# One fifth of the attention's scores is turned by a DMA transpose instead of being computed a second time

### What does this kernel compute?

```python
def _layernorm(x): ...                 # mean and variance over the last axis
def attention(xn, Wq, bq, Wk, bk, Wv, bv):   # 16 heads of 64, query i attends keys |i-j| <= 256
    q = (xn @ Wq.T + bq) / 8
    k = xn @ Wk.T + bk
    v = xn @ Wv.T + bv
    return softmax(band(q @ k.T)) @ v
x = x + _layernorm(attention(_layernorm(x), ...))
h = relu(_layernorm(x) @ W1 + b1)            # W1: 1024 x 4096
x = x + _layernorm(h @ W2 + b2)              # W2: 4096 x 1024
```

### What was edited?

A unit has four T steps instead of five. The blocks of the last query tile with its first four key tiles are taken straight from the S buffer by ScalarE (step R: two exponentials of 512 columns, with the row's own negative maximum as the bias), masked by GpSimd, and turned by one DMA transpose of 128 x 1,024 values to where the product with V reads them. The remaining 16 blocks of a head are packed anew into four T steps.

The S and T steps lose their fixed PSUM buffers. Unit u's S steps are in buffer u mod 2, and unit u's T steps are in the other, which is that of unit u+1's S steps: T begins after step R of unit u+1, and the S steps of unit u+3 after the last exponential of unit u.

In a unit the S steps now come in another order (the four blocks of the diagonal's end first). In the list of TensorE, S and T steps are set at points where the two lanes are level, and most S and T steps are 0.85 to 0.88 of a slot apart instead of one. V's evacuation goes from VectorE (with the bias) to ScalarE (without), and GpSimd adds the bias to the context of each unit, after the product. There are two context buffers instead of three. The early sums of attention and input start every 45 slots instead of 35; pieces of W1 and W2 are loaded somewhat later and farther apart.

```diff
+BLOCKS = (((2, 0), (2, 1), (2, 2), (0, 0)), ((7, 3), (4, 0), (4, 1), (4, 2)), ((1, 0), (1, 1), (5, 1), (5, 2)),
+          ((3, 0), (3, 1), (3, 2), (6, 2)))
+PLACE = {block: (p, i) for p, blocks in enumerate(BLOCKS) for i, block in enumerate(blocks)}
+PLACE.update({(3 + i, 3): (4, i) for i in range(4)})
...
+def scores_at(u, p):
+    if u <= STEADY:
+        return 5 * u - 8 + p
+    if u == STEADY + 1:
+        return 5 * u - 9 + p + (0.83, 0.67, 0.5, 0.33, 0)[p]
+    return 5 * u - 9 + p + (0.25, 0.4, 0.25, 0.12, 0)[p]
+
+
+def turned_at(u, p):
...
+    return 5 * u + (2.401, 3.251, 4.121, 4.95)[p]
...
-    at_a, at_b = 1, pairs // 2
+    at_a, at_b = 9, 18
...
+            at = joint(scores_at(u, p))
+            line += [(at, 0, ("S", u, p)), (at + 0.08, 3, ("M", u, p))]
+        line.append((scores_at(u, 4) + 0.85, 3, ("R", u)))
...
+            at = joint(turned_at(u, p))
+            line += [(at, 0, ("T", u, p)), (at + 0.08, 3, ("X", u, p))]
...
+        line.append((scores_at(u, 4) + 2, 5, ("pd", u)))
...
-    for s, piece in ((311, 0), (314, 2), (last, 1), (last, 3)):
+    for s, piece in ((318, 0), (last, 2), (last, 1), (last, 3)):
         extra[s].append(("w2l", piece))
...
-    ps_S = ps[:, 0:1024]
-    ps_T = ps[:, 1024:2048]
+    ps_A = [ps[:, 0:1024], ps[:, 1024:2048]]
...
+                    if u >= 3:
+                        pe.wait_ge(s_ex, turned_no(u - 3, 3))
...
+                if p == 0 and u + 1 < NU:
+                    pe.wait_ge(s_row, u + 2)
+                for i, (_, qi) in enumerate(BLOCKS[p]):
...
+            elif kind == "R":
+                u = it[1]
+                if u >= 2:
+                    a.wait_ge(s_pd[u % 2], 16 * (u // 2))
+                for hd in range(2):
+                    half = slice(512 * hd, 512 * hd + 512)
+                    at = 24 * (u % 2) + 22 + hd
+                    row = a.activation(pd[u % 2][:, half], ps_A[u % 2][:, half], ACT.Exp,
+                                       bias=neg[:, at:at + 1])._wait_ge(s_neg, u + 1)
+                row.then_inc(s_row, 1)
...
+                a.copy(slot[:, 520 * hv:520 * hv + 520].rearrange("p (h d) -> p h d", d=65)[:, :, 0:64],
+                       ps_J[use[name] % 3].rearrange("p (h d) -> p h d", d=64))._wait_ge(
+                    s_pj, filled[name]).then_inc(s_ja, 1)
...
+            ctx = cx[u % 2][:].rearrange("p (q c) -> p q c", q=4)
+            g.tensor_tensor(ctx, ctx, bv[:, 128 * j:128 * j + 128].unsqueeze(1).to_broadcast([128, 4, 128]),
+                            op=ALU.add)._wait_ge(s_cx, 2 * u + 2).then_inc(s_cb, 1)
...
+                sp.dma_start_transpose(rows_T[u % 3].rearrange("p (c t) -> p c t", c=8), pd[u % 2][:])._wait_ge(
+                    s_rm, u + 1).then_inc(s_pd[u % 2], 16)
```

More of the change, by code:

```diff
@@ L216, in fill @@
 def fill():
-    where, ends = {}, {}
+    timed, ends, joints = [], {}, []
     k0 = 0
@@ L223, in fill @@
         total = max(sum(cost for cost, _ in seq) for seq in full)
-        timed = []
+        starts = [[0], [0]]
+        for lane, seq in enumerate(full):
+            for cost, _ in seq:
+                starts[lane].append(starts[lane][-1] + cost)
+        for a in starts[0]:
+            b = min(starts[1], key=lambda b: abs(b - a))
+            if abs(b - a) < 0.08:
+                joints.append(s0 + min(slots - 0.01, min(a, b) * slots / total) - 1e-4)
         for lane, seq in enumerate(full):
@@ L228, in fill @@
                 if item:
-                    timed.append((at, lane, item))
+                    timed.append((s0 + min(slots - 0.01, at * slots / total), lane, item))
+                    if item[0] in ("h", "mh") or item[0] == "vh" and item[3:] == (3, 7):
+                        ends[item[:3] if item[0] == "vh" else item[:2]] = timed[-1][0]
                 at += cost
[L231 to L235, removed]
@@ L236, in fill @@
-    return where, ends
+    return timed, ends, joints
+def scores_at(u, p):
[5 more added lines that the diff above has]
+def turned_at(u, p):
+    if u == NU - 1:
+        return 5 * u + (1.6, 2.5, 3.4, 4.3)[p]
+    if u < STEADY - 1:
+        return 5 * u + (2.7, 3.6, 4.5, 5.4)[p]
+    if u == STEADY - 1:
+        return 5 * u + (2.5, 3.4, 4.3, 5.15)[p]
+    return 5 * u + (2.401, 3.251, 4.121, 4.95)[p]
@@ L245, with joint @@
-SUM_FIRST = 55
+SUM = (("lc", -2), ("a0", 3), ("lx2", 8), ("a1", 8), ("aa", 9), ("am", 16), ("x0", 18), ("x1", 23), ("st", 26),
+       ("b0", 28), ("b1", 33), ("ba", 34), ("bn", 41))
+SUM_FIRST = 58
 def slot_order():
     first, last = -8, 5 * NU
[L250 to L260, removed]
+    timed, ends, joints = fill()
+    def joint(at):
+        return min(joints, key=lambda x: abs(x - at))
+    extra = {s: [] for s in range(first, last + 2)}
+    line = [(at, 1 + lane, item) for at, lane, item in timed]
+    for u in range(NU):
+        for p in range(5):
+            at = joint(scores_at(u, p))
+            line += [(at, 0, ("S", u, p)), (at + 0.08, 3, ("M", u, p))]
+        line.append((scores_at(u, 4) + 0.85, 3, ("R", u)))
+        for p in range(4):
+            at = joint(turned_at(u, p))
+            line += [(at, 0, ("T", u, p)), (at + 0.08, 3, ("X", u, p))]
+        line.append(((ends["vh", u - 2, 0] + 0.15) if u >= 2 else ends["mh", u] + 0.1, 4, ("mc", u)))
+        if u < NU - 1:
+            for hd in range(2):
+                line.append((ends["vh", u, hd] + 0.1, 4, ("cx", u, hd)))
+        line.append((scores_at(u, 4) + 2, 5, ("pd", u)))
+    line.append((-1.9, 6, ("tr", 7)))
+    for k, name in enumerate(STREAM[:-3]):
+        line.append((ends["h", k] + 0.005, 5, ("ev", name)))
@@ L277, in slot_order @@
         elif g == NGRP - 1:
-            stats = [(198 + 5 * i, 199 + 5 * i) for i in range(4)]
+            stats = [(196 + 5 * i, 199 + 5 * i) for i in range(4)]
             norms = (205, 215)
@@ L315, in slot_order @@
             extra[at[quarter]].append(("w1", piece, quarter))
-    for s, piece in ((311, 0), (314, 2), (last, 1), (last, 3)):
+    for s, piece in ((318, 0), (last, 2), (last, 1), (last, 3)):
         extra[s].append(("w2l", piece))
[L318 to L346, removed]
+    for s in range(first, last + 2):
+        line += [(s + 0.5, 6, item) for item in extra[s]]
+    order = [item for _, _, item in sorted(line, key=lambda x: x[:2])]
     tail = [("h", i // 8, i % 8, 0) for i in range(8 * len(STREAM) - 8 - LAG, 8 * len(STREAM) - 8)]
@@ L429, in build_program @@
     ident = place("ident_sb", [128, 128], BF16)
-    masks = place("masks_sb", [128, 512], BF16)
+    masks = place("masks_sb", [128, 1024], BF16)
     bk = place("bk_sb", [128, 8], F32)
@@ L434, in build_program @@
     b1 = place("b1_sb", [128, 32], F32)
+    pd = [place(f"pd_sb{i}", [128, E], BF16, top + 2048 * i) for i in range(2)]
     b2 = place("b2_sb", [128, E], F32)
@@ L466, in build_program @@
     pT = [place("pT_sb0", [128, 5120], BF16, r2 + 32768), place("pT_sb1", [128, 5120], BF16, r5)]
-    cx = [place(f"cx_sb{i}", [128, 512], F32, r2 + 43008 + 2048 * i) for i in range(3)]
+    cx = [place(f"cx_sb{i}", [128, 512], F32, r2 + 43008 + 2048 * i) for i in range(2)]
+    row_sb = place("row_sb", [128, E], BF16, r2 + 47104)
     xe = [place(f"xe_sb{i}", [128, E], F32, r2 + 32768 + 4096 * i) for i in range(4)]
@@ L543, in build_program @@
     s_T = sem("scoresT_filled")
+    s_row = sem("row_exp_done")
+    s_rm = sem("row_masked")
+    s_pd = [sem(f"row_turned{i}") for i in range(2)]
     s_ex = sem("exp_done")
@@ L548, in build_program @@
     s_cx = sem("ctx_scaled")
-    s_cd = [sem(f"ctx_stored{i}") for i in range(3)]
+    s_cd = [sem(f"ctx_stored{i}") for i in range(2)]
     s_w1 = [sem(f"w1_loaded{i}") for i in range(8)]
@@ L591, in build_program @@
     emptied = {}
-    n_a = n_v = 0
+    n_a = 0
     for it in order:
[L594 to L597, removed]
+        if it[0] == "ev":
             n_a += 1
@@ L625, in pair_no, with prob_cols, turned_no @@
         return 5 * u + p + 1
+    rows_T = [pT[0][:, 4096:5120], pT[1][:, 4096:5120], row_sb[:]]
+    def prob_cols(u, hd, qi, t):
+        pair, i = PLACE[t, qi]
+        if pair == 4:
+            return rows_T[u % 3][:, 512 * hd + 128 * i:512 * hd + 128 * i + 128]
+        return pT[u % 2][:, (2 * pair + hd) * 512 + 128 * i:(2 * pair + hd) * 512 + 128 * i + 128]
+    def turned_no(u, p):
+        return 4 * u + p + 1
     def prep_no(s, k):
@@ L709, in tensor_program @@
                                                                          ("q", g + 1, j))))
-                if p < 4:
-                    skip = first_key(g, p) - p
-                    work = [(4 * g + p, run) for run in ring_runs(4 * g + p + skip, 4 - skip)]
+                    if u >= 3:
+                        pe.wait_ge(s_ex, turned_no(u - 3, 3))
+                if p > 0:
+                    skip = first_key(g, p - 1) - (p - 1)
+                    work = [(4 * g + p - 1, run) for run in ring_runs(4 * g + p - 1 + skip, 4 - skip)]
                 else:
```

(73 more changed lines are left out.)

78 lines of the change are left out of this document (39 added, 39 removed).

### Where does the old version spend its time?

How to read it: one execution, slowest core, us unless ns; L and a number is a source line. 1 busy time by engine, 2 the same in 40 slices (tenths; PEclk the granted TensorE clock), 3 DMA queues, 4 the chain that set the end, 5 groups by cost and what they waited for, 6 DMA issues and landing times.

```text
span 1560.3 us, 40202 instructions; the slowest of 8 cores (1557.3 to 1560.3 us)
## 1 busy us (share of the span) xinstructions
PE 1537.5 (99%) x17576; PEld 934.8 (60%) x17656; DVE 926.9 (59%) x1571; ACT 684.2 (44%) x1002; POOL 393.7 (25%) x570
## 2 busy tenths in 40 slices
PE   7999999999999999999999999999999999999998
PEld 5676877878788888874444444444444444444444
DVE  5678999999999887744553353453452543542323
ACT  4566677777788766662232131231231231221211
POOL 2344555655555667660000000000000000000000
PEclk9999999999999999999999999999999999999999
DMA  9644444544454656778634144233343251332002
GB/s 191 140 114 93 94 100 114 114 100 114 100 121 86 141 93 88 114 153 267 182 108 123 66 135 108 84 119 105 99 126 89 95 149 56 120 95 82 27 16 79
DMA packets 137534, 171.75 MB, mean 110 GB/s; under 512 B 70160, under 2 KB 103184, under 8 KB 135056
## 3 DMA queue, kind: packets, MB, share of 16 engines
q1 hardware_dynamic: 127536, 141.90, 32.4%
q0 software_dynamic: 9824, 27.27, 11.4%
HBM read 126.15 MB, written 58.72 MB: 118 GB/s over the span
## 4 chain that ended last, share of the span: by engine, by line
PE 98%; ACT 1%; DMA 1%; issue 1%; DVE 0%; SPq 0%; ACTq 0%
PE ps L884 27%; PE ps L858 26%; PE ps L840 21%; PE ps L809 8%; PE ps L771 5%; PE ps L759 5%; PE ps L720 4%; PE ps L876 1%; DMA xe_sb<-x 1%; PE ps L827 0%; ACT xnT_sb L1100 0%; DVE neg_sb L969 0%; ACT xn_sb L1095 0%; PE ps L744 0%; PE ps L788 0%
## 5 line engine op out<-in xcount | busy, mean ns | idle before, releaser
L858 PE MATMUL ps<-x2T_sb,w_sb 128*128 128x512 bf16 x1850 | 406.5, 379 | 2.0
L1106 ACT ACTIVATE pT_sb<-ps 128x1024 bf16<-128x1024 f32 x320 | 327.5, 1023 | 169.3 <-PE ps L771 165.4
L1199 POOL TENSOR_TENSOR pT_sb<-pT_sb,masks_sb 128x512 bf16<-128x512 bf16 (+1 forms) x320 | 308.5, 964 | 228.6 <-ACT pT_sb L1106 227.6
L969 DVE TENSOR_REDUCE neg_sb<-ps 128x2 f32<-128x1024 f32 (+2 forms) x256 | 305.8, 1195 | 60.5 <-PE ps L720 57.3
L858 PEld LDWEIGHTS ps<-x2T_sb,w_sb 128*128 128x128 bf16 x1888 | 184.7, 98 | 222.5
L840 PE MATMUL ps<-wv_sb,xnT_sb 64*128 64x512 bf16 x1088 | 278.0, 376 | 0.8 <-ACT qT_sb L1132 0.4
L840 PE MATMUL ps<-xnT_sb,wk_sb 64*128 64x512 bf16 (+1 forms) x1104 | 278.2, 367 | 0.0
L840 PE MATMUL ps<-xnT_sb,wq_sb 64*128 64x512 bf16 (+1 forms) x1104 | 270.6, 354 | 0.0
L884 PE MATMUL ps<-w2a_sb,hb_sb 128*128 128x512 bf16 x970 | 217.8, 379 | 1.2
L809 PE MATMUL ps<-v_sb,pT_sb 64*128 64x65 bf16 x4944 | 201.3, 190 | 0.6 <-issue 0.5
L1030 DVE TENSOR_TENSOR f_sb<-ps,b_sb 128x1024 f32<-128x1024 f32 x31 | 38.0, 1224 | 274.5 <-PE ps L884 274.5
(11 more groups left out here) (108 smaller groups left out, 1680.7 us busy)
## 6 DMA issues: line engine op xcount, KB each, us to landing
x_sb<-x SPq DMA_DIRECT2D x62, 512.0 KB, 4.8
ctx<-cx_sb SPq DMA_DIRECT2D x64, 256.0 KB, 3.0
xo_sb<-x SPq DMA_DIRECT2D x32, 512.0 KB, 4.2
o<-f_sb SPq DMA_DIRECT2D x31, 512.0 KB, 2.9
cl_sb<-ctx SPq DMA_DIRECT2D x28, 512.0 KB, 4.1
x<-x_sb SPq DMA_DIRECT2D x28, 512.0 KB, 5.1
w2b<-w POOLq DMA_DIRECT2D x64, 128.0 KB, 3.2
w_sb<-w POOLq DMA_DIRECT2D x32, 256.0 KB, 5.2
```

Of the source, the lines that this page charges most:

```text
L858: mm = pe.matmul(ps_h[n % 4], w1[:, ci * 1024 + e8 * 128:ci * 1024 + e8 * 128 + 128], x2T[:, e8 * 512:e8 * 512 + 512], start=(e8 == 0), st ...
L969: v.reduce_max(nb[:, 2 * p:2 * p + 2], ps_S.rearrange("p (h k) -> p h k", h=2)[:, :, 0:n], axis=AX, negate=True)._wait_ge(s_S, pair_no(u, ...
L1106: a.activation(pT[u % 2][:, 1024 * p:1024 * p + 1024], ps_T, ACT.Exp)._wait_ge(s_T, pair_no(u, p)).then_inc(s_ex, 1)
L1199: g.tensor_tensor(part, part, mask, op=ALU.mult)._wait_ge(s_ex, pair_no(u, p)).then_inc(s_mk, 1)
```

### How fast was the old version?

| what | value |
|---|---|
| time, median of 3 runs | 1563.5 us (1563.0 to 1564.94) |
| the profiled execution: its time, its span | 1561.91 us, 1560.3 us |
| TensorE busy, share of the span | 1537.5 us, 99% |
| VectorE, ScalarE, GpSimd busy | 926.9, 684.2, 393.7 us |
| granted TensorE clock, mean of each core | 0.999 to 1.0 |
| TensorE's share of the chain that ended last | 98% |
| of it: steps T, selection (L759) and scores (L771) | 5% and 5% |
| of it: steps S (L720) | 4% |
| DMA engines busy from 550 to 700 us | 0.64 |

### What did the forecast say?

TensorE was taken to bound the kernel through the attention. From 1563.5 us, 28 us of removed work came off and 6 us were added, giving 1541.5 us, between 1530 and 1557 us, with chance 0.83 for faster.

### What happened to the run time?

Run time went up by 0.8%.

The changed kernel takes 1575.03 us (median of 6 executions, 1572.09 to 1581.21) against 1563.04 us before (1562.32 to 1564.94): the ratio is 1.008, with a 95% interval of 1.006 to 1.010. It is slower by 0.8%, 12 us. Forecast was 1541.5 us.

The account below looks back on a forecast made before the run.

Parts of the forecast that it names:

- the later weight loads: Start of the FFN: W2's first use lies some 20 us behind the attention's end, so nothing was put down.
- 28 us of TensorE work removed: Attention: one T step fewer per unit, eight selection matmuls and its scores, 0.44 us x 64 units = 28 us saved.
- some 10 us of waits: Attention: 0.1 us lost in each unit's first three gaps, 0.3 us x 55 steady units, less what level lanes win back.
- A T step's cycle of 1.76 us against a spacing of 1.80 us: Attention: slack between T steps shrinks from 0.24 to some 0.04 us; any ScalarE evacuation in between overruns it.
- the way to the other side: Attention: ScalarE's work and the S, R, T buffer chain cost each unit 0.6 us or more, 1574 us; slower had chance 0.11.
- ScalarE keeps room for V's evacuation: Attention: V's evacuation leaves VectorE, 94% busy, for ScalarE, 73% busy, which keeps room; no cost put down.
- The transposes cost nothing on the path: Attention: the new DMA transposes land long before the product that reads them and should cost nothing.

### Why was the prediction wrong?

**The main cause of the 12 us: a late load and a transpose in each other's way at the start of the FFN.** The prediction put nothing down for the later weight loads, since the FFN first uses W2 some 20 us after the attention's end. That step failed, and it alone makes up the loss against the kernel before. It looked at the pieces whose slots had moved, but not at the one whose issue hangs on them: the piece written over the context buffers goes out only when the last context store has landed. On the slowest core that store now goes out 2.3 us later after the last product, behind GpSimd's bias, and takes 18.1 us to land instead of 13.4, behind three W2 pieces instead of two. The piece's lead of 6.0 us over the FFN's next DMA transpose became 0.8 us of lag on the slowest core. Issued ahead it lands in 9 us, issued behind it in 20 to 22 us, with the transpose as slow as it, and TensorE waited 12 to 16 us on five of eight cores. With only that transpose held until the piece had landed, the ratio to the kernel before fell from 1.008 to 0.9995; with W2's first pieces early again it was 1.0019. Late W2 pieces alone, in the kernel before, gave 1.0017, so the rest of the change has its part in the lateness; the bias on GpSimd wasn't tried alone.

The Trainium skill says on its page "Advanced Engine Details and Errata", section "X-Bar Transpose (TRN2)", that transposing DMAs are as fast as plain ones. The trace comes near that in the kernel before: transposes of 256 KB landed in 3.1 us at best and 3.7 us in their median, context stores of the same size in 3.0 us in their median. It does not hold beside a large load: there it took 20.4 us.

**28 us of TensorE work removed.** The work went, 0.44 us a unit, but on a core without long stops the last unit began only 5.9 us earlier (676.3 against 682.2 us). So 22 us came back. The prediction's text works out some 10 us of waits, and its sum then takes off only 6, without a reason; with 10 it would have been 1545.5 us. Either is too small: the size of the waits is the second term that failed. Of the 22 us, the waits of the weight loads below make up some 12 (25 more for exponentials, 13 less for maxima); the rest isn't assigned.

**A T step's cycle of 1.76 us against a spacing of 1.80 us.** The prediction set the time from a T step's start to the end of its exponential against the distance to the next T step. The mechanism was right and the cycle well read: it measured 1.74 us. The spacing was wrong, and so is the "0.85 to 0.88 of a slot" in the description of the change: the list puts steps only where its lanes are level, and the 0.85, 0.87 and 0.83 of a slot of the code are really 0.84, 1.00 and 0.67. At 0.67 x 1.34 + 0.66 = 1.56 us the last step of a unit is 0.2 us too early by itself. Waits for exponentials rose from 2 to 27 us, waits for maxima fell from 17 to 3 us. Even spacing, tried with the transpose held, didn't help (0.9996 against 0.9995), for the waits moved to the row exponentials (28 us): one buffer now carries five S steps, the row exponentials and four T steps in sequence, every two units. The prediction had named this chain, but only in the way to the other side, and priced it at 0.6 us a unit; that way didn't come about, since on a quiet core the attention did gain.

**ScalarE keeps room for V's evacuation.** Half right. With the evacuation given back to VectorE and the FFN's transpose held, the waits for exponentials fell from 27 to 18 us, so the evacuations seem to stand in the way; but the waits for maxima rose to 26 us and the kernel took 1579 us, where it takes 1562 us with the transpose held alone. So the move was good for this list.

**The transposes cost nothing on the path.** Wrong in part. In the changed kernel no product waited for a turned block (with W2's first pieces early again one did, 5.3 us, in the last unit of one core). But the DMA share from 250 to 400 us rose to 0.69 from 0.48, and TensorE stopped for up to 3.4 us, with a mean granted clock of 0.56 in the 5 us around the stop's end. With plain copies in their place the longest stop was 1.9 us and the last unit began within 5 us of the same time on all cores, not 14 us. The 12 stops of 1 us or more end 1.3 to 2.2 us behind the landing of a 16 KB packet of the instruction queue, so by this timing TensorE had run out of instructions, a wait that the prediction had no term for. The transposes lengthen these stops, by the run with copies; how they delay the packets isn't shown.

In sum, for core 7: 8.1 us later at the last unit and 14.2 us more from there on, 22.3 us; for core 3: 5.9 us and 1.9 us earlier. The time is that of the slowest core, and it took the worst of eight. These 22.3 us are of the longest of six executions; the medians differ by 12.

### What carries over to other kernels?

When a load moves, follow also what waits for its queue: the transfer issued last, behind the longest chain of stores and signals, is the one that will be late, and its margin over its neighbours is read in the trace before it is spent. Look for a DMA transpose beside a large load, and order the two with a wait. When two pipelines come to share a buffer, add up the whole sequence through it and compare it with the period: moving steps about inside a full sequence only moves the waits. When an engine stops and no event ends the stop, look for a packet of the instruction queue just ahead of its going on. And a placement constant in the code is not the spacing in the list: read it from the order of the instructions.

### What did the hardware show that was not expected?

- A 1 MB load (128 partitions of 8 KB) issued 0.3 to 2.7 us behind a 256 KB DMA transpose on another queue took 20.1 to 22.2 us, and the transpose 19.9 to 23.3 us; 0.2 to 1.5 us ahead of it, 9.0 to 9.1 us, and the transpose 8.6 to 9.8 us. It isn't a strict rule: with late W2 loads in the old kernel one core landed it in 7.8 us from 0.5 us behind, and with copies in the attention one core in 9.0 us from 1.8 us behind.
- The Trainium skill says on its page "DMA: Bandwidth & Descriptors", section "Queues, rings and completion order", that each DMA engine takes turns between queues packet by packet. That fits two transfers slowing each other, but not the rate of 39 to 132 GB/s for 13 us between stretches of 400 GB/s; no run here shows where that rate comes from.
- TensorE stops of up to 3.4 us that no event in the profile ends. Eleven of the changed kernel's twelve end 1.3 to 1.6 us behind the end of a 16 KB packet in the instruction queue, one 2.2 us behind it; the kernel before, with the same queue but a DMA share of 0.69 instead of 0.86 from 500 to 550 us on core 7, has none. A unit with such a stop took 16.5 us instead of 9.6: 3.4 of the 6.9 us more were idle, and what followed ran at a granted clock of 0.56 and 0.76.
